# Layer 1's feed-forward with reciprocal roots by Ln and Exp, the second product behind the scores, and activation tables loaded by hand

**Profile.** The page is one execution under the profiler, slowest core; times in us unless marked ns, Lnnn a source line. Parts: engine busy times, 40 slices in busy tenths (PEclk is TensorE's granted clock), DMA queues, the critical chain, the costliest instruction groups (busy, mean ns, idle before and its releaser), DMA issues. The chain is left out here.

```text
span 1298.6 us, 32072 instructions; the slowest of 8 cores (1287.0 to 1298.6 us)
## 1 busy us (share of the span) xinstructions
PE 1138.4 (88%) x12372; PEld 766.3 (59%) x12372; DVE 788.6 (61%) x2062; ACT 732.9 (56%) x1464; POOL 303.9 (23%) x265
## 2 busy tenths in 40 slices
PE   6998989977989788999999999998767889889786
PEld 2775746645556356776667667676544456449473
DVE  3732446647845477777867877885269944354332
ACT  3423422227857367777767777776358867235242
POOL 1110000000000364554645546451043000020100
PEclk9997989988999999999999999999769999899976
DMA  2000083013000235334442533331088005000000
GB/s 59 14 2 2 1 261 105 1 34 64 2 1 1 74 101 166 100 107 129 133 145 64 178 93 107 84 100 51 15 219 206 16 13 189 1 1 1 1 2 3
DMA packets 52179, 92.34 MB, mean 71 GB/s; under 512 B 9651, under 2 KB 27693, under 8 KB 50717
## 3 DMA queue, kind: packets, MB, share of 16 engines
q1 hardware_dynamic: 50689, 89.50, 25.0%
q10 hardware_dynamic: 1340, 0.80, 0.3%
HBM read 69.63 MB, written 20.64 MB: 70 GB/s over the span
## 5 line engine op out<-in xcount | busy, mean ns | idle before, releaser
L1687 PE MATMUL ps<-work,prob 128*128 128x128 f32 (+1 forms) x768 | 119.6, 281 | 17.8 <-ACT prob L1727 10.9
L1687 PEld LDWEIGHTS ps<-work,prob 128*128 128x128 f32 (+1 forms) x768 | 93.8, 146 | 58.3 <-ACT prob L1727 38.4
L223 ACT ACT_TABLE_LOAD x81 | 103.9, 1283 | 32.0 <-PEq L145 30.7
L2445 POOL TENSOR_TENSOR rows<-rows,sined 128x1024 f32<-128x1024 f32 x48 | 113.3, 2361 | 32.4 <-DVE sined L2343 32.4
L2064 PE MATMUL ps<-Wqkv,shifted 128*128 128x512 f32 x192 | 101.4, 633 | 15.3 <-POOL shifted L2455 3.8
L2440 POOL TENSOR_TENSOR rows<-rows,lengths 128x1024 f32<-128x1024 f32 x48 | 91.1, 1901 | 89.0 <-DVE lengths L2315 87.4
L211 PE MATMUL ps<-idle 128*128 128x512 bf16 x352 | 97.6, 407 | 7.9 <-PEq L145 7.9
L1751 DVE TENSOR_REDUCE top<-ps 128x1 f32<-128x512 f32 (+1 forms) x128 | 72.5, 581 | 51.1 <-PE ps L1678 50.9
L1727 ACT ACTIVATE prob<-ps,top 128x154 f32<-128x154 f32 (+1 forms) x192 | 83.0, 496 | 9.8 <-DVE top L1751 9.1
L2235 ACT ACTIVATE square<-ps 128x512 f32<-128x512 f32 x96 | 57.0, 597 | 29.0 <-PE ps L2064 27.2
L1654 ACT COPY turned<-ps 128x512 f32<-128x512 f32 (+1 forms) x104 | 60.2, 580 | 19.7 <-PE ps L1687 19.5
(11 more groups left out here) (569 smaller groups left out, 2521.3 us busy)
## 6 DMA issues: line engine op xcount, KB each, us to landing
by_window<-values_of_tokens SPq DMA_DIRECT2D x48, 512.0 KB, 6.3
values_of_tokens<-values SPq DMA_DIRECT2D x24, 512.0 KB, 3.1
Wqkv<-in_L_ffn_Wqkv SPq DMA_DIRECT2D x6, 1536.0 KB, 10.1
relative<-shared SPq DMA_DIRECT2D x8, 768.0 KB, 8.4
window<-relative SPq DMA_DIRECT2D x32, 160.0 KB, 5.9
Wo<-in_L_ffn_Wo SPq DMA_DIRECT2D x6, 512.0 KB, 7.2
gate<-in_L_ffn_gate SPq DMA_DIRECT2D x9, 256.0 KB, 7.8
up<-in_L_ffn_up SPq DMA_DIRECT2D x9, 256.0 KB, 8.0
```

The costliest lines, as they stand in the source:

```text
L223: self.nc.scalar.activation(self.spare[:, self.tables - 1:self.tables], self.const["cols"][:, 0:1], func)
L1687: mm = nc.tensor.transpose(turned_at(i)[:, g, k, :], prob[:, i % PR, g, a:a + m], core.const["ident"])
L2445: nc.gpsimd.tensor_tensor(a, a, sined[:, kind, :], ALU.add).then_inc(added, 1)
```

**Timings so far.**

| | before |
|---|---|
| median of 3 runs | 1303.56 us |
| profiled execution, its time | 1300.52 us |
| profiled execution, span of its slowest core | 1298.6 us |
| spans of the 8 cores | 1287.0 to 1298.6 us |
| mean granted TensorE clock, share of full speed | 0.942 to 0.951 |
| TensorE busy, all of the span | 1138.4 us (88%) |
| VectorE busy | 788.6 us (61%) |
| ScalarE busy | 732.9 us (56%) |
| GpSimd busy | 303.9 us (23%) |
| table loads on ScalarE, all of the span | 96, 1.283 us each |
| 470 to 915 us (layer 1's feed-forward): TensorE busy | 416.80 of 445 us |
| the same: VectorE, ScalarE, GpSimd busy | 338.54, 327.15, 223.33 us |
| the same: granted clock | 0.98 |

**Computes.**

```python
for i in range(6):
    x = attn_layer(shift_tokens(x), Wqkv[i], q_scale[i], k_scale[i], Wo[i]) + x
    x = ffn_layer(shift_tokens(x), ln_g[i], ln_b[i], W1[i], b1[i], W2[i], b2[i]) + x

# attn_layer: 16 heads of 64, windows of 32 tokens that look at their own and the window before
q, k, v = split(x @ Wqkv)
q = q / max(norm(q), 1e-12) * q_scale        # per head; k likewise
q, k = rotary(q), rotary(k)
attn = softmax(where(mask, -max, 8 * q @ k.T))
out = (attn @ v) @ Wo
# ffn_layer: a layer norm over 128 features, a product to 2 x 341, up * gelu(gate), a product back to 128
```

**Modification.**

- In layer 1's feed-forward the reciprocal square roots of the lengths and of the variance are computed on ScalarE as Exp(-0.5 * Ln(x)). The variance product puts its result in all partitions at once (128 columns where it was one), and the spreading product is gone.
- The product of the norm with the reciprocal root goes from VectorE to the head of GpSimd's step; the sum with epsilon on VectorE and the power on GpSimd are gone. VectorE keeps a maximum with 1e-24 ahead of the Ln.
- `narrow` comes behind both halves of the scores, where it lay between them.
- Everywhere in the kernel tables are loaded by an instruction of their own, placed ahead of a wait, and a record of the loaded set leaves out loads of what is there. In layer 1's feed-forward one set serves Ln and Exp, so that two loads a step are left (Gelu ahead of `take_gelu`, Ln and Exp behind it, ahead of `copy_y`).

```diff
+SERVED = {"exp_and_others": (ACT.Exp, ACT.Tanh), "sigmoid_and_others": (ACT.Sigmoid, ACT.Tanh), "sqrt_and_others": (ACT.Sqrt,),
+          "natural_log_exp_and_others": (ACT.Ln, ACT.Exp), "gelu_and_others": (ACT.Gelu, ACT.Tanh), "silu_and_others": (ACT.Silu, ACT.Tanh)}
+SET_OF = {ACT.Exp: "exp_and_others", ACT.Tanh: "sigmoid_and_others", ACT.Sigmoid: "sigmoid_and_others", ACT.Sqrt: "sqrt_and_others",
+          ACT.Ln: "natural_log_exp_and_others", ACT.Gelu: "gelu_and_others", ACT.Silu: "silu_and_others"}
...
-    def bring_table(self, func):
-
-        self.tables += 1
-        self.nc.scalar.activation(self.spare[:, self.tables - 1:self.tables], self.const["cols"][:, 0:1], func)
+    def table(self, func):
+
+        if func in SET_OF and func not in SERVED.get(self.loaded, ()):
+            self.loaded = SET_OF[func]
+            self.nc.scalar.preload_act_table_set(self.loaded)
...
-            core.bring_table(ACT.Sqrt)
+            core.table(ACT.Sqrt)
             for k in range(len(blocks)):
...
+            core.table(ACT.Exp)
             for i in range(n):
                 act.wait_ge(max_found, i + 1)
                 if i >= PR:
                     act.wait_ge(probs_turned, i - PR + 1)
                 src = prob[:, i % PR] if parts_of and parts_of(*steps[i]) else score(i)
                 for g in range(G):
+                    core.table(ACT.Exp)
                     ins = nc.scalar.activation(prob[:, i % PR, g, :], src[:, g, :], ACT.Exp, bias=top[:, i % PR, g:g + 1])
                 ins.then_inc(probs_ready, 1)
...
-        csquare, hold, std, xn = sb([P, P], "csquare"), sb([P, P], "hold"), sb([P, 1], "std"), sb([P, P], "xn")
+        csquare, hold, std, xn = sb([P, P], "csquare"), sb([P, P], "hold"), sb([P, P], "std"), sb([P, P], "xn")
...
             def variance(u):
                 pe.wait_ge(centre_squared, u + 1)
                 pe.wait_ge(held, u + 1)
-                nc.tensor.matmul(small(2)[:, 0:1], csquare, core.const["mean"][:, 0:1], start=True, stop=True).then_inc(var_done, 1)
-
-            def spread_std(u):
-                pe.wait_ge(std_inverted, u + 1)
-                nc.tensor.matmul(small(3), std.broadcast_to([P, P]), core.const["ident"], start=True, stop=True).then_inc(spread, 1)
+                nc.tensor.matmul(small(2), core.const["mean"], csquare, start=True, stop=True).then_inc(var_done, 1)
 
...
                 if live(a):
                     project(a, 1)
-                if live(e):
-                    spread_std(e)
                 if live(c):
                     turn_probs(c, 0)
...
                 if live(b):
                     begin_scores(b)
                     scores(b, 0)
+                    scores(b, 1)
                 if live(e):
                     narrow(e)
-                if live(b):
-                    scores(b, 1)
                 if live(c):
                     project_out(c)
 
         @block.scalar
         def _(act):
-            def root_lengths(u):
-                act.wait_ge(summed, 2 * u + 2)
-                nc.scalar.activation(lengths[:, u % 2], lengths[:, u % 2], ACT.Sqrt).then_inc(rooted, 1)
+            def invert_lengths(u):
+                act.wait_ge(floored, u + 1)
+                core.table(ACT.Ln)
+                nc.scalar.activation(lengths[:, u % 2], lengths[:, u % 2], ACT.Ln).then_inc(length_logs, 1)
+                act.wait_ge(length_logs, u + 1)
+                core.table(ACT.Exp)
+                nc.scalar.activation(lengths[:, u % 2], lengths[:, u % 2], ACT.Exp, scale=-0.5).then_inc(inverted, 1)
+
+            def invert_std(u):
+                act.wait_ge(var_done, u + 1)
+                if u:
+                    act.wait_ge(gained, u)
+                core.table(ACT.Ln)
+                nc.scalar.activation(std, small(2), ACT.Ln, bias=eps).then_inc(std_logs, 1)
+                act.wait_ge(std_logs, u + 1)
+                core.table(ACT.Exp)
+                nc.scalar.activation(std, std, ACT.Exp, scale=-0.5).then_inc(std_inverted, 1)
...
             def take_exp(u):
                 act.wait_ge(max_taken, u + 1)
+                core.table(ACT.Exp)
                 nc.scalar.activation(score, score, ACT.Exp).then_inc(probs_ready, 1)
...
                 if live(b):
                     for i in range(4):
                         copy_heads(b, i)
+                if live(e):
+                    invert_std(e)
                 if live(a):
                     make_square(a, 1)
                 if live(e):
...
                 if live(e):
-                    core.bring_table(ACT.Gelu)
+                    core.table(ACT.Gelu)
                     take_gelu(e)
+                if live(a):
+                    core.table(ACT.Ln)
                 if live(c):
                     copy_y(c)
                 if live(a):
-                    core.bring_table(ACT.Sqrt)
-                    root_lengths(a)
+                    invert_lengths(a)
                     copy_values(a)
                 if live(b):
-                    core.bring_table(ACT.Exp)
                     take_exp(b)
 
         @block.vector
         def _(dve):
-            def invert_lengths(u):
-                dve.wait_ge(rooted, u + 1)
-                one = lengths[:, u % 2]
-                nc.vector.tensor_scalar(one, one, 1e-12, None, ALU.max).then_inc(floored, 1)
-                dve.wait_ge(floored, u + 1)
-                nc.vector.reciprocal(one, one).then_inc(inverted, 1)
+            def floor_lengths(u):
+                dve.wait_ge(summed, 2 * u + 2)
+                nc.vector.tensor_scalar(lengths[:, u % 2], lengths[:, u % 2], 1e-24, None, ALU.max).then_inc(floored, 1)
...
-            def keep_variance(u):
-                dve.wait_ge(var_done, u + 1)
-                if u:
-                    dve.wait_ge(spread, u)
-                nc.vector.tensor_scalar(std, small(2)[:, 0:1], eps, None, ALU.add).then_inc(var_kept, 1)
-
-            def gain_norm(u):
-                dve.wait_ge(spread, u + 1)
-                nc.vector.tensor_tensor(hold, small(3), hold, ALU.mult).then_inc(gained, 1)
-
...
-                if live(e):
-                    keep_variance(e)
                 if live(c):
                     scale_probs(c)
-                if live(e):
-                    gain_norm(e)
                 if live(a):
...
                     sum_squares(a, 1)
-                    invert_lengths(a)
+                    floor_lengths(a)
                 if live(b):
                     take_max(b)
...
-            def power(u):
-                pool.wait_ge(var_kept, u + 1)
-                nc.gpsimd.tensor_tensor(std, std, minus_half, ALU.pow).then_inc(std_inverted, 1)
-
             def scale(u, kind):
                 pool.wait_ge(inverted, u + 1)
                 pool.wait_ge(added, 2 * u + kind + 1)
                 a = by_head(rows[:, (2 * u + kind) % 4, :])
                 nc.gpsimd.tensor_tensor(a, a, per_head(lengths[:, u % 2, kind, :]), ALU.mult).then_inc(scaled, 1)
+
+            def gain_norm(u):
+                pool.wait_ge(std_inverted, u + 1)
+                pool.wait_ge(held, u + 1)
+                nc.gpsimd.tensor_tensor(hold, hold, std, ALU.mult).then_inc(gained, 1)
...
                 a, e = s, s - FFN
                 if live(e):
-                    power(e)
+                    gain_norm(e)
                 if live(a):
                     add(a, 0)
```

More of the change, by code:

```diff
@@ L124, in __init__ @@
         self.later = []
-        self.tables = 0
+        self.loaded = None
         self.due = ()
@@ L320, in _ @@
                 if by_act[j]:
+                    core.table(func)
                     act.wait_ge(product_done, j + 1)
@@ L451, in _ @@
                 act.wait_ge(var_done, k + 1)
+                core.table(ACT.Sqrt)
                 nc.scalar.activation(by_tile(std[:, k], k), by_tile(bank(k, 1), k), ACT.Sqrt, bias=eps[0:step]).then_inc(rooted, 1)
             if then:
-                core.bring_table(then)
+                core.table(then)
             if gain is not None:
@@ L1176, in head_norms @@
         block, squared, summed, rooted, floored, inverted, spread, normed = mem.enter_context(core.stage(
-            "squared", "summed", "rooted", "floored", "inverted", "spread", "normed"))
+            "squared", "summed", "floored", "length_logs", "inverted", "spread", "normed"))
         @block.tensor
@@ L1433, in _ @@
             def _(act):
+                core.table(ACT.Exp)
                 act.wait_ge(shifted, 1)
                 nc.scalar.activation(logits, logits, ACT.Exp).then_inc(exp_done, 1)
+                core.table(ACT.Silu)
                 for i in range(U):
@@ L1967, in l1_ffn @@
         top, sums = sb([P, H16], "top"), sb([P, H16], "sums")
-        csquare, hold, std, xn = sb([P, P], "csquare"), sb([P, P], "hold"), sb([P, 1], "std"), sb([P, P], "xn")
+        csquare, hold, std, xn = sb([P, P], "csquare"), sb([P, P], "hold"), sb([P, P], "std"), sb([P, P], "xn")
```

(16 more changed lines are left out.)

**Estimate beforehand.** The prediction took a softmax loop through VectorE and TensorE to set layer 1's feed-forward step; 18 us from steps, about 1 from filling and draining and about 5 from loads elsewhere made 24 us less: 1280 us, between 1270 and 1291 us.

**After the run.** The edit saved 1.2% of the run time.

The changed kernel takes 1289.26 us (median of 7 runs) beside 1304.91 us for the kernel before in the same comparison. The ratio of the runs is 0.9884, 95% interval [0.9865, 0.9902], which is 15.1 us (12.8 to 17.6 us) less. A few executions, of either kernel, had one die at a lower clock and took up to 1386 us; the ratios here leave them out.

The account below looks back on a forecast made before the run.

Parts of the forecast that it names:

- filling and draining: Start and end of the pipeline in layer 1's feed-forward: a gain of about 1 us.
- The size of the step: Layer 1's feed-forward: a step falls from 18.62 us to 17.85 us once the second product leaves the softmax loop.
- The 0.1 to 0.2 us: Layer 1's feed-forward: the square root on ScalarE holds up the squares and shifted norm by 0.1 to 0.2 us.
- the way to a slower kernel: Layer 1's feed-forward: Ln, Exp, then GpSimd's product delay second rotations and widening product over 1 us a step; about 1308 us; slower 0.03.
- ScalarE's loads there already lie in its waits, so I give that nothing: Layer 1's feed-forward: table loads fall from three to two a step, with their small activations; counted as no gain.
- 0.75 us less, 24 times, is 18 us: Layer 1's feed-forward: each of 24 pipeline steps is shorter by 0.75 us, together 18 us.
- The 5 us for 15 automatic loads elsewhere: Outside layer 1's feed-forward: 15 loads of 1.28 us move ahead of waits; a third on the path gives about 5 us.

**Why the prediction was right, and where it missed.**

The forecast was 1280 us, 24 us less; measured were 1289.26 us and 15.1 us less. The direction and the main cause held; several terms of the sum did not, and the time lies only 1.7 us inside the upper end of the stated range (1270 to 1291 us). That it lies inside is in part luck: the gain of an undisturbed step was put too low and the loss in disturbed steps at nothing, and the two errors partly cancel. For layer 1's feed-forward 19 us were forecast (18 by the steps, 1 by filling and draining); the stage, here the stretch from the first to the last of its exponentials of the scores, gained 10.2 us.

- The cause: layer 1's feed-forward has a loop of 18.6 us a step through the softmax, and the second feed-forward product (`narrow`), between the two halves of the scores, lay in it. Put behind them it leaves the loop. This is what the kernel gains by: with nothing but this order changed it took 10.5 us less (ratio 0.992, interval 0.9885 to 0.9956), and with all of the change but this order only 2.1 us less (0.9984, 0.9964 to 1.0004). Right, and as forecast.
- The size of the step: forecast was 17.85 us, measured 17.46 us. The product took 0.87 us by its rows, but the scores with it between them took 2.51 us on core 0 (mid-stage steps) and 1.48 us without it, so 1.03 us left the loop (rows below, core 0 of the kernel before: 541.14 + 0.86 - 539.49 = 2.51 us). The 0.1 to 0.2 us that the logarithm and exponential in ScalarE's queue were to cost didn't come; norm and tables together, with the old order, took 0.13 us off the step, so the way to a slower kernel that the forecast named (these two delaying the second rotations by over 1 us) didn't open.

```profile
539.49 0.86 PE L2111 MATMUL ps<-keys,queries 64*32 64x64 f32 x64
540.27 0.94 PE L2183 MATMUL ps<-prod,W 128*128 128x128 f32 x6
541.14 0.86 PE L2111 MATMUL ps<-keys,queries 64*32 64x64 f32 x64
```

- "ScalarE's loads there already lie in its waits, so I give that nothing" was wrong once the order is changed. With the order alone the step was 17.87 us, as the root of the lengths stood behind a 1.28 us load and VectorE's reciprocal then held up the maximum by 0.40 us. The new place of the load with the roots by Ln and Exp gives 0.41 us a step on top of the order, 8.6 us in 21 undisturbed steps; which of the two gives it wasn't separated. Hardly any of it is left in the time: the stage took 423.0 us with the order alone and 422.4 us with the whole change, as 5.9 us went in disturbed steps (21.6 us above the undisturbed ones beside 15.7 us) and 2.6 us in the last interval (17.45 us beside 14.88 us).
- The step that failed most is the product "0.75 us less, 24 times, is 18 us": it took every step to be an undisturbed one. At the length of the undisturbed step 21 steps would have given 21 x 1.15 = 24.2 us, but 12.5 us came back in disturbed ones. TensorE's stops in the middle of its small matmuls, each ending 1.1 to 1.7 us behind a 16384-byte packet of instructions, grew from 6.2 to 13.8 us a core, and the granted clock behind such stops was short of full by 5.1 us in sum, 1.3 us before. The two grew by 7.6 and 3.8 us, together 11.4 of the 12.5 us. The cause is the traffic of the weight loads, on DMA engines that the instructions use too: with the loads of four of the six blocks left out the stops fell to 2.5 us, the clock loss to nothing, and the stage from 422.4 to 405.1 us. With the step slowed to 18.54 us by idle matmuls and the loads kept, the stops were 7.8 us. That fits a shorter step leaving an instruction packet less time to arrive, but the idle matmuls were also a pause ahead of the small ones, so the reason why the new order has more stops isn't fully shown.
- The Trainium skill's page "Runtime: NRT & Kernel Launch", section "Instruction fetch mechanics", states that the sequencer fetches blocks of 16 KiB ahead by its own DMA queue and that the cost of a block's border is mostly hidden. The trace agrees on the size of the packets (16384 bytes) and differs on the cost where other DMA traffic is heavy: single stops reach 2.74 us (core 7, at 640.6 us). The measurement decides.
- "Filling and draining the pipeline gains about 1 us" was wrong in sign: the first interval between two exponentials shrank by 0.3 us and the last grew by 1.8 us. In the last, 1.28 us are a table load that now lies on the path; the rest isn't accounted for. The load that a new tile's step places early isn't placed once there is no new tile. The kernel's record of the loaded set then puts it behind the wait, here on ScalarE of core 4, with the exponential of the scores and one step later the logarithm of the variance behind it:

```profile
884.63 1.28 ACT L230 ACT_TABLE_LOAD   x1 [5.13 <-DVE ps L2394]
885.93 1.01 ACT L2307 ACTIVATE ps<-ps 128x1024 f32<-128x1024 f32 x1
...
888.01 1.28 ACT L230 ACT_TABLE_LOAD   x1 [0.63 <-PE ps L2181]
889.30 0.37 ACT L2253 ACTIVATE std<-ps,work 128x128 f32<-128x128 f32 x1
```

- The 5 us for 15 automatic loads elsewhere, "a third of them on the path", stay open. As a sum the term is off: a third of 15 loads at 1.28 us is 6.4 us. The whole change took 15.1 us off (12.8 to 17.6), 10.2 us of it in the stage, which leaves about 5 us for everything else. All of the change but the order took only 2.1 us off the whole (4.7 us less to 0.5 us more), 1.7 us of it in the stage (432.7 to 431.0 us), which leaves 0.4 us. In the profiled executions, medians of the cores, the time ahead of the stage is 466.2 us before and 465.3 us after, and behind it 395.2 and 393.2 us; the kernel with the order put back has 467.6 and 396.0 us. So anything from 0 to 5 us fits.

The Trainium skill's page "ScalarE: Activation LUTs", section "What ACT_TABLE_LOAD costs", gives 1283 ns for a load and about 1380 ns for a drain with it. The trace has the 1283 ns; a drain isn't seen in it: in the fence above the exponential starts at 885.93 us, 0.02 us behind the load's end (884.63 + 1.28 = 885.91 us), and a load that comes straight behind a copy starts 0.02 us behind the copy's end (874.19 + 1.05 = 875.24 us, same core):

```profile
874.19 1.05 ACT L2297 COPY turned<-ps 128x512 f32<-128x512 f32 x2
875.26 1.28 ACT L230 ACT_TABLE_LOAD   x1
876.56 0.88 ACT L2292 ACTIVATE gelu<-ps,vec 128x128 f32<-128x128 f32 x3
```

So a load on the chain is priced here at 1.28 us.

**What to carry to other kernels.**

A piece of work that stands between two halves of what a loop waits for is in the loop, even if nothing in the loop waits for its result; put it where the loop's other engine works anyway. Before multiplying a shorter step by the number of steps, look at how many steps are undisturbed, and at how full the DMA engines are when TensorE runs many small matmuls: its instructions came by the same engines here, and the kernel with the shorter step met more late ones. When a pipeline hoists a table load into a wait, look at its last steps as well, where the hoisting branch is dead.

**What the runs showed of the hardware that was not expected.**

- TensorE's instructions arrive late under DMA load: stops of up to 2.74 us (changed kernel, core 7) in the middle of a run of matmuls, without a semaphore, ending 1.1 to 1.7 us behind the end of a 16384-byte instruction packet. With the weight loads of four blocks left out, 2.5 us a core are left of 13.8 us. The packets take nearly the same time with and without these loads, 1.17 and 1.11 us on average.
- A stop costs a second time: after 2.05 us without TensorE work the granted clock was 0.50 over the next 3.38 us, and two products took 2.07 us where they take 1.12 us. On the 8 cores of the changed kernel the granted clock fell to 0.50 between the second and the last but one exponential of the scores 18 times, each time during such a stop or shortly behind it; with the weight loads of four blocks left out it never fell there.
